# One projection of four, its square and its rotation moved to a later place in each visit of a six-layer network

## The chip, the cores and the metric

One core of a Trainium2 chip runs the whole kernel. The core has four engines that compute, each with a queue of its own that runs in order: TensorE (PE, matrix products and transposes), VectorE (DVE), ScalarE (ACT) and GpSimdE (POOL); SyncE (SP) starts transfers. They wait for each other by semaphores. The metric is the device time of one execution in microseconds (us).

## The reference

Four blocks, one after another, with a layer norm behind each: a causal attention, a mixture of experts, a local attention with top-k, and a network of six layers. The change touches only the network, on 16 sequences of 256 tokens and 128 channels:

```
for i in range(DEPTH):                                # DEPTH = 6
    x = attn_layer(shift_tokens(x), Wqkv[i], q_scale[i], k_scale[i], Wo[i]) + x
    x = ffn_layer(shift_tokens(x), ln_g[i], ln_b[i], W1[i], b1[i], W2[i], b2[i]) + x

def attn_layer(x, Wqkv, qs, ksc, Wo):                 # 16 heads of 64
    q, k, v = split(x @ Wqkv)
    q = l2norm(q) * qs;  k = l2norm(k) * ksc
    q = q * cos * scale + rotate_half(q) * sin * scale        # k likewise with 1 / scale
    out = local_attention(q, k, v)                    # windows of 32, one looked back
    return out @ Wo

def ffn_layer(x, g, bln, W1, b1, W2, b2):
    a, gate = split(layernorm(x) * g + bln @ W1 + b1)
    return a * gelu(gate) @ W2 + b2
```

## The kernel before

The network is `l1_network`. Everything stays in SBUF: the activations transposed (`XS`, channels by tokens), the weights of the layer at hand. Work goes in visits: `visit(l, b, j, ...)` is one layer l, one sequence b, one half j of 128 tokens (a tile). A layer has 16 x 2 = 32 visits, six layers have 192. Each engine has its own `visit`, which writes out by hand in which order it does its share; nothing else schedules the work.

A visit is a software pipeline over three tiles. For the tile that `ahead(b, j)` names (two half-sequences further) it makes the query and key projections and what follows from them. For the tile that `turned(b, j)` names (the next) it turns the normed queries and keys. For the tile (b, j) itself it makes scores and exponentials, and for the tile that `earlier(b, j)` names (the one before) it weighs the values, turns the result, multiplies by `Wo` and adds to the residual.

The projection of a tile comes in four chunks of 512 columns: chunks 0 and 1 are keys, 2 and 3 queries. Chunk c passes these steps:

- TensorE: `project_qk` (lines 2098 to 2103), one product of 128 x 128 by 128 x 512 in fp32, which the trace shows as two matmuls. It writes the PSUM bank c % 2, so chunk 2 waits until chunk 0 is rotated, and chunk 3 until chunk 1 is (line 2100).
- ScalarE: `square` (2353 to 2356) into `n_sq`.
- VectorE: `rotate` (2499 to 2505) into `n_tt`, after the square; `sum_squares` (2507 to 2514) sums the squares of two chunks, 0 and 1 or 2 and 3.
- GpSimdE: `add` (1999 to 2006) puts the rotary products together in `n_pre`. When both halves of a sequence have their sums of squares, in visits with j = 1, `inverse_norms` (2008 to 2035) makes the inverse norms by Newton steps; then `norm` (2037 to 2043) writes `n_nq` in four parts, which TensorE turns by `turn_qk` (2110 to 2114, called turn(0) to turn(3) below) and ScalarE copies to `n_qkT`.

The attention of the earlier tile passes `weigh` (2163 to 2176) on TensorE, `norm_output` on VectorE, `turn_output` (2116 to 2120) on TensorE, two copies to `n_OT` on ScalarE (`copy_output`, 2371 to 2374), and `output` (2122 to 2127) on TensorE, which waits for both copies (line 2123). VectorE's `add_attention` (2546 to 2550) waits for `output`. The scores of (b, j) go to VectorE's `maxima` (maximum and subtraction), ScalarE's `exps`, and TensorE's `turn_weights`.

The feed-forward part of a pair of sequences is spread over four visits: raw turn and statistics in the visit with b even and j = 1 (`ff_turn`, `stats`), normalising in b odd, j = 0, two of three hidden products in b odd, j = 1, and the third and the output product in b even, j = 0 (`hidden`, `ff_out`, VectorE's `gated`, `add_ff`).

Of the kernel before, what the change touches and what calls it, by code (L numbers as in the profile page):

```python
# [1666 lines left out]
def l1_network(nc, env, weights, consts):  # L1667
# [75 lines left out]
    with ExitStack() as ctx:  # L1743
# [336 lines left out]
        def _(pe):  # L2080
# [161 lines left out]
            def visit(l, b, j, at, first, last):  # L2242
# [19 lines left out]
                def project(c):  # L2262
                    if proj:
                        if (qb, qj) == (NB, 0):
                            pe.wait_ge(s_wq[c], 16 * (l + 2))
                        project_qk(tile, qb % NB, qj, c)
# [29 lines left out]
                if back:  # L2296
                    for f in range(2):
                        turn_output(g - 1, f, bank("o", eb, ej, f))
                project(2)
                if back:  # L2300
                    if (eb, ej) == (0, 0):
                        pe.wait_ge(s_wo, 16 * (l + 1))
                    output(g - 1, ej, bank("y", eb, ej, 0))
# [11 lines left out]
                    else:  # L2315
                        ff_out(Q, bank("out", p, 0, 0))
                turn(1)
                project(3)
                turn(2)
                turn(3)  # L2320
                if ff and b % 2 and j == 1:
                    hidden(Q, 1, g)

# [26 lines left out]
        def _(act):  # L2350
# [71 lines left out]
            def visit(l, b, j, at, first, last):  # L2422
# [23 lines left out]
                if back:  # L2446
                    for f in range(2):
                        copy_output(g - 1, ej, f, at["o", eb, ej, f][0])
                if proj:
                    square(tile, 2)  # L2450
                exps(g, 0)
                exps(g, 1)
                copy(0)
# [9 lines left out]
                    copy_raw(Q)  # L2463
                copy(1)
                if proj:
                    square(tile, 3)
                copy(2)
                copy(3)
                if ff and b % 2 and j == 1:
                    gelu(Q, 1)  # L2470

# [15 lines left out]
        def _(dve):  # L2487
# [114 lines left out]
            def visit(l, b, j, at, first, last):  # L2602
                N = l * NB + b
                g = 2 * N + j
                qb, qj = ahead(b, j)
                eb, ej = earlier(b, j)
                proj, back = qb < NB or not last, not (first and (b, j) == (0, 0))
                p = ff_pair(b, j)
                Q, ff = l * NG + p, not (first and p < 0)
                tile = 2 * (l * NB + qb) + qj  # L2610
                if ff and b % 2 == 0 and j == 0:
                    gated(Q, 1)
                if back:
                    norm_output(g - 1, ej)
                if ff and b % 2 == 0 and j == 0:
                    gated(Q, 2)
                if (qb, qj) == (NB, 0) and not last:
                    after(dve, s_t, 4 * tile)
                    tables(l + 1)
                if ff and b % 2 and j == 0:  # L2620
                    make_shift(Q)
                if proj:
                    rotate(tile, qj, 0)
                    rotate(tile, qj, 1)
                maxima(g, j)
                if proj:
                    rotate(tile, qj, 2)
                if back:
                    add_attention(g - 1, eb % NB, ej, at["y", eb, ej, 0][0])
                if proj:  # L2630
                    sum_squares(l * NB + qb, qb % 2, qj, 0)
                sum_exps(g, j)
                if ff:
                    if b % 2 and j == 1:
                        if p == 0:
                            dve.wait_ge(s_wf, W_F * (l + 1))
                        gated(Q, 0)
                    elif b % 2 == 0 and j == 1:
                        stats(Q)
                    elif b % 2 == 0:  # L2640
                        add_ff(Q, p % NG, at["out", p, 0, 0][0])
                if proj:
                    rotate(tile, qj, 3)
                    sum_squares(l * NB + qb, qb % 2, qj, 1)

# [167 lines left out]
```

## Time and profile before

| | |
|---|---|
| time, median of 3 runs (lowest, highest) | 4475.17 us (4471.74, 4476.09) |
| the profiled execution's own time | 4476.09 us |
| its span, first to last instruction | 4474.3 us |
| mean granted TensorE clock, share of full | 0.957 |
| busy: TensorE products, TensorE weight loads | 4011.1 us (90%), 2733.0 us (61%) |
| busy: VectorE, ScalarE, GpSimdE | 3350.9 us (75%), 2549.0 us (57%), 2263.7 us (51%) |
| `project_qk` (line 2101) | 1536 matmuls, mean 613 ns |
| `square` (line 2356) | 768, mean 599 ns |
| `rotate` (line 2503) | 768, mean 1219 ns |

A busy share is an average over the whole span, in which the first quarter is other blocks. A TensorE row's length runs to the modelled end of its last product, and the next step starts before that, so a step's cost in the queue is read from the start of one row to the start of the next. An idle time in square brackets at a row's end is that of the engine just before the row, with what ended it.

### The profile page before, as it was taken

The numbers are of one execution on the slowest core, as the hardware profiler recorded it, in microseconds if no ns is written. First come the engines' busy times: TensorE is split into PE (matmuls) and PEld (weight loads), VectorE is DVE, ScalarE is ACT, GpSimd is POOL, SyncE is SP. The second block draws the span as 40 slices with busy tenths as digits, with TensorE's granted clock in tenths as the row PEclk, the third lists the DMA queues.
The fourth block names the chain that finished last, engine by engine and source line by source line (L and its number), as shares of the span: only waits on it lengthen the run. The fifth ranks groups of instructions, "written<-read, shape, count | busy, mean of one in ns | idle before, by whom it ended". The sixth has DMA issues, their size and how long they took to land. (4 is left out here: it accounts for less than half of the span.)

```text
span 4474.3 us, 176762 instructions
## 1 busy us (share of the span) xinstructions
PE 4011.1 (90%) x69459; PEld 2733.0 (61%) x69459; DVE 3350.9 (75%) x6660; ACT 2549.0 (57%) x5258; POOL 2263.7 (51%) x3052
## 2 busy tenths in 40 slices
PE   7999549677999999999999999999999999999995
PEld 5777326564666666666666666666666666666663
DVE  4767341677888887888788887888878888888884
ACT  4777434123566665666566665666656666656662
POOL 0000000104766666666566666666666666667661
PEclk9999669798999999999999999999999999999998
DMA  1000004002222222222222222222222222222221
GB/s 43 5 5 3 1 22 103 7 0 63 66 57 61 62 79 61 62 57 61 71 69 62 58 63 73 66 61 58 61 74 66 62 57 65 75 64 60 60 60 28
DMA packets 457941, 238.77 MB, mean 53 GB/s; under 512 B 42374, under 2 KB 448340, under 8 KB 457172
## 3 DMA queue, kind: packets, MB, share of 16 engines
q1 hardware_dynamic: 457172, 228.08, 19.6%
q8 instruction: 536, 8.78, 0.8%
q14 instruction: 233, 1.91, 0.1%
HBM read 32.92 MB, written 2.10 MB: 8 GB/s over the span
## 5 line engine op out<-in xcount | busy, mean ns | idle before, releaser
L2006 POOL TENSOR_TENSOR n_pre<-n_tt 128x512 f32<-128x512 f32 x768 | 967.8, 1278 | 851.8 <-DVE n_tt L2503 830.8
L2503 DVE TENSOR_TENSOR n_tt<-n_pp,n_rot 128x1024 f32<-128x1024 f32 x768 | 921.1, 1219 | 114.2 <-ACT n_sq L2356 105.0
L2101 PE MATMUL n_pp<-n_wqkv,XS 128*128 128x512 f32 x1536 | 787.4, 613 | 10.0 <-DVE n_tt L2503 7.4
L2042 POOL TENSOR_TENSOR n_nq<-n_pre,n_rn 128x512 f32<-128x512 f32 x768 | 777.7, 1045 | 31.1 <-POOL n_rn L2029 24.3
L2356 ACT ACTIVATE n_sq<-n_pp 128x512 f32<-128x512 f32 x768 | 459.8, 599 | 534.3 <-PE n_pp L2101 530.9
L2368 ACT COPY n_qkT<-n_pp 128x512 f32<-128x512 f32 x768 | 432.8, 593 | 243.8 <-PE n_pp L2113 241.3
L2113 PEld LDWEIGHTS n_pp<-ident,n_nq 128*128 128x128 f32 x3072 | 355.6, 141 | 204.4 <-issue 168.7
L2512 DVE TENSOR_REDUCE n_ss<-n_sq 128x16 f32<-128x1024 f32 x384 | 466.3, 1214 | 5.8
L2113 PE MATMUL n_pp<-ident,n_nq 128*128 128x128 f32 x3072 | 440.8, 275 | 27.0 <-DVE XS L2583 16.6
L2125 PEld LDWEIGHTS n_pp<-n_OT,n_wo 128*128 128x128 f32 x3072 | 357.4, 191 | 153.3 <-ACT n_OT L2374 151.6
L2519 DVE TENSOR_REDUCE n_nm<-n_pS 128x8 f32<-128x512 f32 x384 | 246.7, 684 | 198.7 <-PE n_pS L2147 198.6
L2125 PE MATMUL n_pp<-n_OT,n_wo 128*128 128x128 f32 x3072 | 388.4, 280 | 5.2 <-ACT n_OT L2374 3.7
L2106 PE MATMUL n_pp<-n_wqkv,XS 128*128 128x512 f32 x768 | 363.9, 596 | 0.0
L2374 ACT COPY n_OT<-n_pp 128x512 f32<-128x512 f32 x384 | 206.6, 589 | 254.4 <-PE n_pp L2119 252.8
L2101 PEld LDWEIGHTS n_pp<-n_wqkv,XS 128*128 128x128 f32 x1536 | 251.1, 193 | 159.8 <-issue 110.8
L2172 PE MATMUL n_pW<-n_Vx,n_ET 64*32 64x64 f32 x12288 | 291.3, 225 | 62.9 <-issue 62.8
L2172 PEld LDWEIGHTS n_pW<-n_Vx,n_ET 64*32 64x32 f32 x12288 | 250.5, 105 | 128.2 <-issue 128.0
L2172 PE MATMUL n_pW<-n_V,n_ET 64*32 64x64 f32 x12288 | 298.0, 226 | 30.2 <-issue 30.2
L2542 DVE TENSOR_TENSOR n_On<-n_pW,n_ri 128x512 f32<-128x512 f32 x384 | 246.4, 683 | 100.0 <-PE n_pW L2172 99.5
L2147 PE MATMUL n_pS<-n_qkT 64*32 64x64 f32 (+1 forms) x24576 | 284.5, 221 | 10.6 <-issue 9.5
L2147 PEld LDWEIGHTS n_pS<-n_qkT 64*32 64x32 f32 x24576 | 277.5, 105 | 24.7 <-issue 14.4
L2362 ACT COPY n_Vn<-n_pp 128x512 f32<-128x512 f32 x384 | 225.1, 586 | 108.0 <-PE n_pp L2106 108.0
(261 smaller groups left out, 7029.9 us busy)
## 6 DMA issues: line engine op xcount, KB each, us to landing
n_V<-n_Vn SPq DMA_DIRECT2D x768, 128.0 KB, 2.4
n_Vx<-n_Vn SPq DMA_DIRECT2D x384, 128.0 KB, 2.4
n_Vx<-n_Vn SPq DMA_DIRECT2D x576, 64.0 KB, 2.1
n_wqkv<-in_L_ffn_Wqkv SPq DMA_DIRECT2D x36, 256.0 KB, 2.9
e_w<-in_L_ffn_w SPq DMA_DIRECT2D x32, 256.0 KB, 2.9
m_Y<-e_ye SPq DMA_DIRECT2D x64, 64.0 KB, 2.1
n_wo<-in_L_ffn_Wo SPq DMA_DIRECT2D x6, 512.0 KB, 4.1
a_xs<-in_L_attn_x SPq DMA_DIRECT2D x16, 128.0 KB, 2.1
```

What stands on the lines that cost most here:

```text
L2006: nc.gpsimd.tensor_tensor(d, s[0], s[1][:, :, ::-1, :], ALU.add).then_inc(s_add, 1)
L2042: nc.gpsimd.tensor_tensor(nq[:, r, :].rearrange("p (h d) -> p h d", d=D), d, bcast(rn[:, j, t, 8 * half:8 * half + 8], 2, D), ALU.mult).th ...
L2101: nc.tensor.matmul(pp[:, c % 2, :], XS[:, b, j * P:(j + 1) * P], wqkv[:, t * I + 512 * half:t * I + 512 * half + 512], start=True, stop=Tr ...
L2106: nc.tensor.matmul(pp[:, bank, :], XS[:, b, j * P:(j + 1) * P], wqkv[:, 2 * I + 512 * half:2 * I + 512 * half + 512], start=True, stop=Tru ...
L2113: last = nc.tensor.transpose(pp[:, bank, g * P:(g + 1) * P], nq[:, r, g * P:(g + 1) * P], ident[:, :])
L2125: last = nc.tensor.matmul(pp[:, bank, 0:P], wo[:, k, :], OT[:, j, k % 2, k // 2, :], start=(k == 0), stop=(k == I // P - 1))
L2147: last = nc.tensor.matmul(pS[W * w:W * w + W, e, i * 2 * W + o:(i + 1) * 2 * W], qkT[r:r + D, 0, i, q:q + W], qkT[r:r + D, 1, i, lo:q + W] ...
L2172: last = nc.tensor.matmul(pW[W * w:W * w + W, f, o:o + D], ET[r:r + D, e, c, W * w:W * w + W], v[r:r + D, u, m, o:o + D], start=True, stop ...
L2356: nc.scalar.activation(sq[:, c, :], pp[:, c % 2, :], ACT.Square).then_inc(s_sq, 1)
L2368: nc.scalar.copy(qkT[:, t, 4 * half:4 * half + 4, j * P:(j + 1) * P], pp[:, bank, :].rearrange("p (g q) -> p g q", g=4)).then_inc(s_qkT, 1)
L2503: nc.vector.tensor_tensor(tt[:, c, :, :].rearrange("p s (h d) -> p s h d", d=D), bcast(pp[:, c % 2, :].rearrange("p (h d) -> p h d", d=D), ...
L2512: nc.vector.tensor_reduce(ss[:, u, j, t, :], sq[:, 2 * half:2 * half + 2, :].rearrange("p k (h d) -> p (k h) d", d=D), AX.X, ALU.add).then ...
```

## The change

In each visit `project(2)` moves on TensorE from between `turn_output` and `output` to between turn(1) and turn(2), where `project(3)` was, and `project(3)` moves behind turn(3). On ScalarE `square(2)` moves from ahead of `exps` to behind copy(1), and `square(3)` behind copy(3). On VectorE `rotate(2)` moves from between `maxima` and `add_attention` to just ahead of `rotate(3)`. GpSimdE and SyncE are as before. No instruction is added or removed.

```diff
@@ TensorE, visit
                 if back:
                     for f in range(2):
                         turn_output(g - 1, f, bank("o", eb, ej, f))
-                project(2)
-                if back:
                     if (eb, ej) == (0, 0):
                         pe.wait_ge(s_wo, 16 * (l + 1))
                     output(g - 1, ej, bank("y", eb, ej, 0))
...
                 turn(1)
-                project(3)
+                project(2)
                 turn(2)
                 turn(3)
+                project(3)
                 if ff and b % 2 and j == 1:
                     hidden(Q, 1, g)
@@ ScalarE, visit
                         copy_output(g - 1, ej, f, at["o", eb, ej, f][0])
-                if proj:
-                    square(tile, 2)
                 exps(g, 0)
                 exps(g, 1)
                 copy(0)
...
                 copy(1)
                 if proj:
-                    square(tile, 3)
+                    square(tile, 2)
                 copy(2)
                 copy(3)
+                if proj:
+                    square(tile, 3)
@@ VectorE, visit
                 maxima(g, j)
-                if proj:
-                    rotate(tile, qj, 2)
                 if back:
                     add_attention(g - 1, eb % NB, ej, at["y", eb, ej, 0][0])
...
                 if proj:
+                    rotate(tile, qj, 2)
                     rotate(tile, qj, 3)
                     sum_squares(l * NB + qb, qb % 2, qj, 1)
```

What this does to TensorE's queue around `output`, in a visit of the first layer (the difference; L2147 are the scores, L2119 is `turn_output`, L2101 a projection chunk, L2125 `output`, L2113 turn(0)):

```order
 L2147 MATMUL n_pS<-n_qkT 32x64 x64
 L2119 MATMUL n_pp<-ident,n_On 128x128 x8
-L2101 MATMUL n_pp<-n_wqkv,XS 128x512
 L2125 MATMUL n_pp<-n_OT,n_wo 128x128 x8
 L2113 MATMUL n_pp<-ident,n_nq 128x128 x4
```

The projection chunk between `turn_output` and `output` is gone. At the end of the same visit (L2101 the chunk that was third in the queue's order, L2113 turn(2) and turn(3), L2172 `weigh` of the next visit):

```order
 L2101 MATMUL n_pp<-n_wqkv,XS 128x512
 L2113 MATMUL n_pp<-ident,n_nq 128x128 x8
+L2101 MATMUL n_pp<-n_wqkv,XS 128x512
 L2172 MATMUL n_pW<-n_Vx,n_ET 32x64 x2
 L2172 MATMUL n_pW<-n_V,n_ET 32x64 x2
```

One chunk still stands ahead of the last turns, and the other now stands behind them, next to `weigh`. VectorE's queue in a visit with b even and j = 0, before, from the last subtraction of `maxima` on (L2503 `rotate`, L2549 and L2550 `add_attention`, L2512 `sum_squares`, L2531 and L2534 the sums of the exponentials, L2583 `add_ff`, L1866 waits):

```order
L2524 TENSOR_TENSOR n_E<-n_pS,n_nm 128x512
L1866 REGISTER_ALU x2
L2503 TENSOR_TENSOR n_tt<-n_pp,n_rot 128x1024
L2549 TENSOR_TENSOR XS<-n_pp,XS 64x128
L2550 TENSOR_TENSOR XS<-n_pp,XS 64x128
L1866 REGISTER_ALU
L2512 TENSOR_REDUCE n_ss<-n_sq 128x16
L2531 TENSOR_REDUCE n_rs<-n_E 128x8 x2
L2534 RECIPROCAL n_ri<-n_rs 128x16
L2583 SCALAR_TENSOR_TENSOR XS<-n_pp,n_b,XS 64x2x256 x2
L1866 REGISTER_ALU x2
L2503 TENSOR_TENSOR n_tt<-n_pp,n_rot 128x1024
```

And now, with each line number one lower (L2502 `rotate`, L2548 `add_attention`, L2511 `sum_squares`, and so on):

```order
L2523 TENSOR_TENSOR n_E<-n_pS,n_nm 128x512
L2548 TENSOR_TENSOR XS<-n_pp,XS 64x128
L2549 TENSOR_TENSOR XS<-n_pp,XS 64x128
L1866 REGISTER_ALU
L2511 TENSOR_REDUCE n_ss<-n_sq 128x16
L2530 TENSOR_REDUCE n_rs<-n_E 128x8 x2
L2533 RECIPROCAL n_ri<-n_rs 128x16
L2582 SCALAR_TENSOR_TENSOR XS<-n_pp,n_b,XS 64x2x256 x2
L1866 REGISTER_ALU x2
L2502 TENSOR_TENSOR n_tt<-n_pp,n_rot 128x1024
L1866 REGISTER_ALU x2
L2502 TENSOR_TENSOR n_tt<-n_pp,n_rot 128x1024
```

The rotation between the subtraction and `add_attention` has moved behind `add_ff`, so two rotations stand together there.

## Rows read from the trace of the kernel before

**Rows 1.** The page: busy us of each engine, share of the span, instructions.

```profile
PE 4011.1 (90%) x69459; PEld 2733.0 (61%) x69459; DVE 3350.9 (75%) x6660; ACT 2549.0 (57%) x5258; POOL 2263.7 (51%) x3052
```

**Rows 2.** TensorE's timeline: start, us, engine, line, operation, output<-input, count, idle before.

```profile
2502.17 0.25 PE L2172 MATMUL n_pW<-n_Vx,n_ET 64*32 64x64 f32 x2
...
2503.58 1.13 PE L2101 MATMUL n_pp<-n_wqkv,XS 128*128 128x512 f32 x2
...
2509.81 1.09 PE L2119 MATMUL n_pp<-ident,n_On 128*128 128x128 f32 x8
...
2526.46 1.09 PE L2119 MATMUL n_pp<-ident,n_On 128*128 128x128 f32 x8
2527.39 1.02 PE L2101 MATMUL n_pp<-n_wqkv,XS 128*128 128x512 f32 x2
2528.43 2.02 PE L2125 MATMUL n_pp<-n_OT,n_wo 128*128 128x128 f32 x16
2530.29 0.60 PE L2113 MATMUL n_pp<-ident,n_nq 128*128 128x128 f32 x4
...
2533.75 1.02 PE L2101 MATMUL n_pp<-n_wqkv,XS 128*128 128x512 f32 x2
2534.61 1.13 PE L2113 MATMUL n_pp<-ident,n_nq 128*128 128x128 f32 x8
2535.58 1.02 PE L2203 MATMUL n_pS<-n_xnT,n_w 128*128 128x512 f32 x2
```

**Rows 3.** Waits of TensorE, 1000 to 4400: waiter, releaser, us in total, times, longest.

```profile
PE n_pW L2172 <- issue: 93.0, 66, 3.3
PE n_pp L2113 <- DVE XS L2583: 16.6, 46, 0.4
PE n_pW L2159 <- ACT n_E L2378: 12.7, 47, 1.2
```

**Rows 4.** VectorE's timeline, same stretch.

```profile
2504.16 1.22 DVE L2503 TENSOR_TENSOR n_tt<-n_pp,n_rot 128x1024 f32<-128x1024 f32 x1
...
2508.69 2.34 DVE L2503 TENSOR_TENSOR n_tt<-n_pp,n_rot 128x1024 f32<-128x1024 f32 x2
2510.96 1.27 DVE L2519 TENSOR_REDUCE n_nm<-n_pS 128x8 f32<-128x512 f32 x2
...
2530.49 0.28 DVE L2549 TENSOR_TENSOR XS<-n_pp,XS 64x128 f32<-64x128 f32 x1 [0.18 <-PE n_pp L2125]
```

**Rows 5.** ScalarE's timeline, same stretch.

```profile
2527.21 1.07 ACT L2374 COPY n_OT<-n_pp 128x512 f32<-128x512 f32 x2 [1.67 <-PE n_pp L2119]
2528.45 0.60 ACT L2356 ACTIVATE n_sq<-n_pp 128x512 f32<-128x512 f32 x1 [0.17 <-PE n_pp L2101]
```

**Rows 6.** TensorE's timeline in the last visits.

```profile
4369.97 2.02 PE L2125 MATMUL n_pp<-n_OT,n_wo 128*128 128x128 f32 x16 [0.87 <-ACT n_OT L2374]
4372.86 0.63 PE L2113 MATMUL n_pp<-ident,n_nq 128*128 128x128 f32 x4 [0.86 <-POOL n_nq L2042]
```

**Rows 7.** VectorE's timeline in the last visits.

```profile
4372.03 0.28 DVE L2549 TENSOR_TENSOR XS<-n_pp,XS 64x128 f32<-64x128 f32 x1 [1.44 <-PE n_pp L2125]
```

**Rows 8.** GpSimdE's timeline in three visits with j = 1.

```profile
2527.37 4.05 POOL L2042 TENSOR_TENSOR n_nq<-n_pre,n_rn 128x512 f32<-128x512 f32 x4 [0.25 <-POOL n_rn L2029]
...
2597.04 4.05 POOL L2042 TENSOR_TENSOR n_nq<-n_pre,n_rn 128x512 f32<-128x512 f32 x4 [0.25 <-POOL n_rn L2029]
...
4371.67 4.05 POOL L2042 TENSOR_TENSOR n_nq<-n_pre,n_rn 128x512 f32<-128x512 f32 x4 [0.24 <-POOL n_rn L2029]
```

**Rows 9.** TensorE's timeline in the second of them.

```profile
2598.54 0.60 PE L2113 MATMUL n_pp<-ident,n_nq 128*128 128x128 f32 x4
```

**Rows 10.** Short windows: window, us, five engines' busy us, PEclk (granted), DMA, GB/s.

```profile
4366.00:4374.00 8.00, 6.15 (x171) 5.45 (x172) 4.37 (x9) 3.31 (x6) 5.73 (x15) 1.00 0.44 113
...
1860.00:1862.00 2.00, 2.00 (x4) 0.92 (x4) 1.56 (x3) 0.60 (x1) 1.25 (x5) 0.67 0.03 8
1862.00:1864.00 2.00, 2.00 (x3) 0.71 (x3) 1.52 (x2) 0.60 (x1) 1.26 (x5) 0.50 0.00 0
```

## The prediction, written before the changed kernel ran

> **What bounds the kernel now.** I read the page first, then TensorE's timeline over one ordinary visit, then the waits of TensorE over all six layers, and last the other engines' timelines beside it. A visit is one pass of the body for one half-sequence (b, j); the network has 6 x 32 = 192, and they fill the span from about 1110 to 4400 us, so 17.1 us each.
>
> The page gives TensorE 4011.1 us of 4474.3, VectorE 3350.9, ScalarE 2549.0, GpSimdE 2263.7 [rows 1]. A busy share says little for a pipelined TensorE, so the timeline decides. There its steps stand end to start: turn_output at 2526.46, project(2) at 2527.39, output at 2528.43, turn(0) at 2530.29; later project(3) at 2533.75, turn(2) and turn(3) at 2534.61, the next step at 2535.58 [rows 2]. The waits agree: over 3400 us the largest are 93.0 us of "issue" inside weigh (the engine waited for nothing that the profile shows), 16.6 us for VectorE's feed-forward addition and 12.7 us for the exponentials [rows 3]. So in most visits TensorE sets the pace and has nearly nothing idle.
>
> The exception is the visit with b even and j = 1, where VectorE also makes the feed-forward statistics. Neither its rotations at 2504.16 and 2508.69 nor the maxima at 2510.96 have a wait in front; the two rotations end where the maxima start [rows 4]. TensorE had gone on from the scores to turn_output at 2509.81 [rows 2]. From such a visit to the next, VectorE sets the pace.
>
> **The change, part by part.** No instruction is added or removed. On each of three engines chunk 2 moves later and chunk 3 is put behind the last turns; GpSimdE's order is untouched. Durations are of the profiled execution (4476.09 us itself; the median, 4475.17, is 0.9 below, too little to matter).
>
> *project(2) loses its place in the shadow of a copy.* output may start only when ScalarE has copied both halves of the turned output: 2527.21 for 1.07, so to 2528.28 [rows 5]. TensorE's last turn ends its turn in the queue at 2527.39, and output starts at 2528.43 [rows 2]. The 1.04 us between them hold project(2) today. Without it output starts no earlier. The trace has the very case: the last visits have no projection left, and there output waits 0.87 us for the copy [rows 6]. In its new place project(2) takes its own time in the queue, which is 0.86 us, from project(3) at 2533.75 to the next turn at 2534.61 [rows 2]. Nothing stands idle there to take it. The bounds of this term are 0 (all of it lands in gaps that exist) and 0.86 us; I take 0.86, as the rows of the new place are end to start. It exists in 188 visits: 192 less the first, which has no earlier tile, and the last three, which project nothing. 47 of these are the visits that VectorE paces, so 141 x 0.86 = 121 us.
>
> *VectorE waits where it rotated.* Between the maxima and the attention addition it now rotates chunk 2, and then waits 0.18 us for output [rows 4]. Without the rotation it waits 1.44 us, as it does in a last visit [rows 7]. The rotation comes later at its full length, so where VectorE paces a visit, 1.44 - 0.18 = 1.26 us is added. 47 x 1.26 = 59 us. Bounds: 0.86 (TensorE's own addition is the least) and 1.44.
>
> *The chain of the norms starts later.* With j = 0 the second sum of squares lets GpSimdE make the inverse norms and norm the next tile, and turn(0) of the j = 1 visit needs the first part. That sum needs project(3), which now comes after turn(2) and turn(3): 2535.58 - 2534.61 = 0.97 us later, seen from the next visit's turns. What slack is there? Of the four parts normed from 2527.37 in 4.05 us [rows 8] the first is ready near 2528.38 (a quarter), and turn(0) starts at 2530.29 [rows 2]: 1.91. In another visit the parts start at 2597.04 [rows 8], the first is ready near 2598.05 and turn(0) starts at 2598.54 [rows 9]: 0.49. The hand-over itself: start 4371.67 [rows 8], ready 4372.68, the waiting turn(0) at 4372.86 [rows 6]: 0.18. So the slacks are 1.73 and 0.31, and the waits after the change 0 and 0.97 - 0.31 = 0.66. I take half of the 48 visits of b odd, j = 1 at each: 24 x 0.66 = 16 us. The other 48 visits with j = 1 are those that VectorE paces, and a TensorE wait of this size hides under the 1.26 above (the rotations there come after the statistics). Bounds: 0, and 0.97 in all 96, 93 us.
>
> *What gets better.* square(2) no longer stands ahead of the exponentials, nor ahead of the table load that precedes them where a Gelu came before. The 12.7 us of waits for the exponentials [rows 3] should mostly go: I take -10 us; bounds 0 and -12.7.
>
> *What I cost at nothing.* Banks: project(2) and (3) need rotations 0 and 1, done long before. project(0) and (1) of the next visit need rotations 2 and 3, now later: rotation 3 is done after the product's 1.02 [rows 2], the square's 0.60 [rows 5] and its own 1.22 [rows 4], 2.84 us and some 0.15 for hand-overs, so 3.0 after project(3) starts. project(1) starts 0.86 + 1.41 (weigh, from 2502.17 to project(0) at 2503.58 [rows 2]) + 0.86 = 3.13 after it. That cover is 0.1 us thin. Where it fails each missing 0.1 us costs up to 19 us in all. GpSimdE is busy for 51% of the span [rows 1], and its queue is passed by nothing. The value copies and SyncE's moves depend on project_v, which keeps its place.
>
> Sum: 121 + 59 + 16 - 10 = 186; 4476 + 186 = 4662, stated as 4665.
>
> One rule weighed against this. The page's busy shares are 61% for weight loads, 75% for VectorE [rows 1]. The Trainium skill (Perfetto Trace Analysis, Identifying the Most-Contended Engine) says that matmul occupancy is a poor measure of TensorE's headroom and that weight-load occupancy should stand for it; by that VectorE would be the most contended engine here and TensorE would have room. By that rule the result is rival B below. This trace speaks against it: TensorE's steps stand end to start [rows 2], and it is VectorE that waits for output, 0.18 us [rows 4].
>
> **The rivals.**
>
> A. *The displaced work lands in existing idle time.* For it: 93.0 us of "issue" idle inside weigh and 16.6 + 12.7 us of waits [rows 3], which a slower pace could absorb if they are a matter of elapsed time (instructions that arrive late, a result that would be ready by then). Against it: they sit in a few visits, not beside the new places. If 93.0 goes: 4662 - 93 = 4569; if half: about 4615.
>
> B. *VectorE sets the pace everywhere.* Each of 188 visits pays 1.26 instead of 0.86: 188 x 1.26 + 16 - 10 = 243, so 4719. For it: the cover of only 0.1 us above. Against it: in the visit at 2526 to 2535 TensorE's steps have no gap for a wait on VectorE [rows 2].
>
> C. *The norm chain bites in all 96 visits, on TensorE's path*: 121 + 59 + 93 - 10 = 263, so 4739. For it: slack already down to 0.31 and, in the last visit, a wait of 0.86 [rows 6]. Against it: 1.73 in the other visit.
>
> D. *TensorE's clock falls.* After a stall of some 2 us in weigh the granted clock stood at 0.67 and then 0.50, the level of 1.2 GHz, for two slices of 2 us [rows 10], 4 us at about 0.58, a loss of 1.7 us. If half the 96 visits with j = 1 had that: +80, so 4742. Against it: the last visit, with idle times of 0.87 and 0.86 us close together, kept 1.00, the level of 2.4 GHz [rows 10].
>
> E. *Not slower.* TensorE is only apparently full, the moved projection is hidden, and the earlier attention addition, sums and exponentials pay: VectorE does the addition before the rotation, which releases bank and exponentials earlier, worth the 12.7 and 16.6 us of waits [rows 3]: 4447. It decides only if output starts earlier without the projection ahead of it; the 0.87 us wait of the last visits [rows 6] speaks plainly against that.
>
> **How the numbers follow.** Forecast 56%, its own range 4635 to 4695 (the absorbed part of 93.0 from below, C's share from above). A 13%, B 13%, C 7%, D 7%, E 4%. The range reaches to half of A below and takes in B, C and D's lower parts above: 4605 to 4740, leaving out the far side of A, E and the upper end of D. 0.2% is 9 us, about what a measurement of this kernel can tell from no change. Faster: 2%, same: 2% (both from E), slower: 96%.
>
> **What would show it.** TensorE should show about 188 waits of output for the copy of some 0.87 us (now in the last visits only), together 160 to 165 us, and its busy time should hardly change. VectorE should wait about 1.3 to 1.4 us before the attention addition in most visits. turn(0) should wait for GpSimdE in some tens of visits with j = 1, 16 to 60 us in all. The waits for the exponentials should all but vanish. The spacing of visits should grow by 0.9 us in three of four and by 1.3 in the fourth. I am wrong if output starts right behind the turns, if the idle time in weigh shrinks by as much as the new waits bring, or if project(0) or project(1) waits for a rotation in most visits (rival B), or if the granted clock falls below the 0.957 mean.

## The result and the profile after

The changed kernel takes 4599.48 us (median of 4 runs, 4594.91 to 4605.34), the kernel before 4475.51 (4 runs). The ratio is 1.028, with a 95% interval of 1.0262 to 1.0298: slower by 124 us. The forecast was 4665 in a range of 4605 to 4740, so the direction was right and the size too large: 190 us forecast, 124 measured, and the median 5.5 us below the range. The profiled execution spans 4603.8 us, 129.5 more than before.

The page of the changed kernel: the span, the busy line, the granted TensorE clock in 40 slices, and three TensorE groups with their busy time, mean, and the idle time ahead of them.

```profile
span 4603.8 us, 176762 instructions
...
PE 3985.8 (87%) x69459; PEld 2732.1 (59%) x69459; DVE 3360.7 (73%) x6660; ACT 2572.4 (56%) x5258; POOL 2266.0 (49%) x3052
...
PEclk9999579888999999999999999999999999999997
...
L2125 PE MATMUL n_pp<-n_OT,n_wo 128*128 128x128 f32 x3072 | 389.9, 280 | 164.9 <-ACT n_OT L2373 164.9
L2113 PE MATMUL n_pp<-ident,n_nq 128*128 128x128 f32 x3072 | 444.7, 276 | 82.1 <-POOL n_nq L2042 64.2
...
L2172 PE MATMUL n_pW<-n_Vx,n_ET 64*32 64x64 f32 x12288 | 286.9, 225 | 32.3 <-issue 32.3
```

TensorE's busy time fell although it does the same work (against [rows 1]), the idle time ahead of `output` (L2125) is 164.9 us, and the one ahead of the transposes of the normed queries and keys (L2113) 82.1. From the eleventh slice on, where the network runs, the granted clock is at 9 tenths or more in all but the last slice; over the same slices this line reads the same before, but for the last, so the clock's difference has to be read in finer slices (below).

TensorE's waits over the network, from 1000 to 4530 us of the span: who waited for whom, us in total, times, longest. They answer to [rows 3].

```profile
PE n_pp L2125 <- ACT n_OT L2373: 164.1, 191, 1.1
PE n_pp L2113 <- POOL n_nq L2042: 64.2, 68, 3.1
PE n_pW L2172 <- issue: 47.6, 53, 2.0
PE n_pp L2113 <- DVE XS L2582: 16.7, 46, 0.4
PE n_pp L2101 <- DVE n_tt L2502: 14.9, 29, 1.4
...
PE n_pW L2159 <- ACT n_E L2377: 2.1, 1, 2.1
```

Most of the waits that were predicted are there: 191 waits of `output` for the copy, 0.86 each (four of them were there before); 68 waits of turn(0) for the norms, with 64.2 us a little above the 16 to 60 forecast; the waits for the exponentials down from 12.7 to 2.1; few waits for a rotation (14.9 us). What I had not put into the sum is the third line: the issue waits inside `weigh`, idle time for which the profile names nobody, fell from 93.0 to 47.6 us. The spacing of visits did not come as forecast: it grew on average by 1.31 us from b even, j = 1 to the next, by 0.28 in the visit behind it, by 1.13 from b odd, j = 1, and fell by 0.09 from b even, j = 0, where 1.3 in one and 0.9 in each of the other three was expected.

One visit of TensorE's timeline, with b odd and j = 1, the counterpart of [rows 2]:

```profile
2575.72 1.09 PE L2119 MATMUL n_pp<-ident,n_On 128*128 128x128 f32 x8
2577.68 2.02 PE L2125 MATMUL n_pp<-n_OT,n_wo 128*128 128x128 f32 x16 [0.87 <-ACT n_OT L2373]
2579.54 0.60 PE L2113 MATMUL n_pp<-ident,n_nq 128*128 128x128 f32 x4
2579.98 1.04 PE L2159 MATMUL n_pW<-ident,n_E 128*128 128x128 f32 x8
...
2582.57 0.60 PE L2113 MATMUL n_pp<-ident,n_nq 128*128 128x128 f32 x4
2583.01 1.02 PE L2101 MATMUL n_pp<-n_wqkv,XS 128*128 128x512 f32 x2
2583.87 1.13 PE L2113 MATMUL n_pp<-ident,n_nq 128*128 128x128 f32 x8
2584.84 1.02 PE L2101 MATMUL n_pp<-n_wqkv,XS 128*128 128x512 f32 x2
2585.70 1.02 PE L2203 MATMUL n_pS<-n_xnT,n_w 128*128 128x512 f32 x2
```

`turn_output` at 2575.72 and `output` at 2577.68 are 1.96 us apart, as before (2526.46 to 2528.43, 1.97), now with 0.87 of it idle. turn(1) at 2582.57 to `project(2)` to turn(2) at 2583.87 is as before too; then `project(3)` at 2584.84 stands where `hidden` stood, and costs 0.86. VectorE in the same visit, the maxima and the attention addition:

```profile
2575.94 1.29 DVE L2518 TENSOR_REDUCE n_nm<-n_pS 128x8 f32<-128x512 f32 x2 [1.31 <-PE n_pS L2147]
...
2579.74 0.28 DVE L2548 TENSOR_TENSOR XS<-n_pp,XS 64x128 f32<-64x128 f32 x1 [1.32 <-PE n_pp L2125]
```

It waits 1.32 us for `output`, where it had waited 0.18 [rows 4]. In the visit after the next, GpSimdE's first normed part and the turn(0) that waits for it:

```profile
2617.79 4.05 POOL L2042 TENSOR_TENSOR n_nq<-n_pre,n_rn 128x512 f32<-128x512 f32 x4 [0.25 <-POOL n_rn L2029]
```

```profile
2618.98 0.63 PE L2113 MATMUL n_pp<-ident,n_nq 128*128 128x128 f32 x4 [1.12 <-POOL n_nq L2042]
```

This is a visit with b even and j = 1. The first of four parts is ready at about 2618.8, and turn(0) has waited 1.12 us; before, the two slacks shown were 1.73 and 0.31.

To see where the time went, I cut TensorE's timeline at the starts of its steps and summed each piece over 183 visits (all but the first and last few). "Turns" is from turn(1) to the start of `weigh`, with a projection or two in it.

| piece, us summed over 183 visits | before | after | difference |
|---|---|---|---|
| turn_output to output | 357.0 | 357.9 | +0.9 |
| output to turn(0) | 347.3 | 406.8 | +59.5 |
| turn(0) to turn_weights | 98.7 | 82.3 | -16.4 |
| turn_weights to turn(1) | 409.9 | 395.2 | -14.7 |
| turns: turn(1) to weigh | 534.2 | 688.2 | +154.0 |
| weigh to project(0) | 444.4 | 407.5 | -36.9 |
| project(0) to masks | 683.0 | 667.7 | -15.3 |
| masks and scores | 306.8 | 297.3 | -9.5 |
| sum | 3181.3 | 3302.9 | +121.6 |

The last three pieces hold no changed instruction, and together give 61.7 us back. They hold mainly two things: the issue waits (45.4 us less in `weigh`, 5.7 less in the scores) and time at the lower clock. Cut into slices of 2 us, the network before had 25 slices of 1650 with a granted clock under 0.8; the changed kernel has 2 of 1700. The row of one long stretch, before and after (window, length, five engines' busy us, granted clock, DMA share, GB/s):

```profile
2500.00:3000.00 500.00, 476.01 (x9477) 317.20 (x9478) 408.55 (x602) 301.17 (x536) 328.15 (x435) 0.99 0.25 64
```

```profile
2500.00:3000.00 500.00, 456.41 (x9116) 307.74 (x9114) 397.49 (x579) 296.77 (x521) 318.05 (x425) 1.00 0.24 63
```

The Trainium skill (TensorE: Matmul & The Clock Gate, "A second HAM failure mode: psum-queue depth-cycling") tells of a bf16 kernel in which frequent small idle times between groups of matmuls made the clock swing between its levels. Here 191 waits of 0.86 us did not: the clock is nearer 1.00 than before. The slow slices before go with the rarer and longer issue waits: they form 11 stretches (one of them in [rows 10]), and within 5 us ahead of each, or in it, stands an issue wait of 1.9 to 3.3 us. Both became fewer together; that the one made the other is an inference. The measurement decides.

### The profile page after: what moved, and what is told of

It reads as the page before. It is cut to its first block and busy times, and to the rows that moved or that the text cites. A ratio compares the mean times of both kernels' runs of the same rounds, so it can differ in the third digit from the quotient of the medians.

```text
span 4603.8 us, 176762 instructions
## 1 busy us (share of the span) xinstructions
PE 3985.8 (87%) x69459; PEld 2732.1 (59%) x69459; DVE 3360.7 (73%) x6660; ACT 2572.4 (56%) x5258; POOL 2266.0 (49%) x3052
## 5 line engine op out<-in xcount | busy, mean ns | idle before, releaser
L2502 DVE TENSOR_TENSOR n_tt<-n_pp,n_rot 128x1024 f32<-128x1024 f32 x768 | 917.6, 1219 | 204.3 <-ACT n_sq L2355 198.3
L2101 PE MATMUL n_pp<-n_wqkv,XS 128*128 128x512 f32 x1536 | 778.2, 606 | 15.9 <-DVE n_tt L2502 14.9
L2125 PE MATMUL n_pp<-n_OT,n_wo 128*128 128x128 f32 x3072 | 389.9, 280 | 164.9 <-ACT n_OT L2373 164.9
L2113 PE MATMUL n_pp<-ident,n_nq 128*128 128x128 f32 x3072 | 444.7, 276 | 82.1 <-POOL n_nq L2042 64.2
L2113 PEld LDWEIGHTS n_pp<-ident,n_nq 128*128 128x128 f32 x3072 | 350.3, 141 | 271.8 <-issue 231.2
L2125 PEld LDWEIGHTS n_pp<-n_OT,n_wo 128*128 128x128 f32 x3072 | 359.4, 192 | 204.3 <-ACT n_OT L2373 201.8
L2511 DVE TENSOR_REDUCE n_ss<-n_sq 128x16 f32<-128x1024 f32 x384 | 466.2, 1214 | 5.8
L2106 PE MATMUL n_pp<-n_wqkv,XS 128*128 128x512 f32 x768 | 361.0, 592 | 0.0
L2172 PEld LDWEIGHTS n_pW<-n_Vx,n_ET 64*32 64x32 f32 x12288 | 249.1, 105 | 182.3 <-issue 182.3
L2101 PEld LDWEIGHTS n_pp<-n_wqkv,XS 128*128 128x128 f32 x1536 | 247.6, 190 | 164.4 <-issue 80.4
L2172 PE MATMUL n_pW<-n_Vx,n_ET 64*32 64x64 f32 x12288 | 286.9, 225 | 32.3 <-issue 32.3
L2172 PE MATMUL n_pW<-n_V,n_ET 64*32 64x64 f32 x12288 | 293.0, 226 | 15.3 <-issue 15.3
L2147 PEld LDWEIGHTS n_pS<-n_qkT 64*32 64x32 f32 x24576 | 276.2, 105 | 16.0 <-issue 5.5
L2147 PE MATMUL n_pS<-n_qkT 64*32 64x64 f32 (+1 forms) x24576 | 280.5, 221 | 4.3 <-issue 3.8
L2377 ACT ACTIVATE n_E<-n_E 128x512 f32<-128x512 f32 x384 | 232.4, 629 | 84.9 <-DVE n_E L2523 84.3
```

What stands on the lines that cost most here:

```text
L2101: nc.tensor.matmul(pp[:, c % 2, :], XS[:, b, j * P:(j + 1) * P], wqkv[:, t * I + 512 * half:t * I + 512 * half + 512], start=True, stop=Tr ...
L2106: nc.tensor.matmul(pp[:, bank, :], XS[:, b, j * P:(j + 1) * P], wqkv[:, 2 * I + 512 * half:2 * I + 512 * half + 512], start=True, stop=Tru ...
L2113: last = nc.tensor.transpose(pp[:, bank, g * P:(g + 1) * P], nq[:, r, g * P:(g + 1) * P], ident[:, :])
L2125: last = nc.tensor.matmul(pp[:, bank, 0:P], wo[:, k, :], OT[:, j, k % 2, k // 2, :], start=(k == 0), stop=(k == I // P - 1))
L2147: last = nc.tensor.matmul(pS[W * w:W * w + W, e, i * 2 * W + o:(i + 1) * 2 * W], qkT[r:r + D, 0, i, q:q + W], qkT[r:r + D, 1, i, lo:q + W] ...
L2172: last = nc.tensor.matmul(pW[W * w:W * w + W, f, o:o + D], ET[r:r + D, e, c, W * w:W * w + W], v[r:r + D, u, m, o:o + D], start=True, stop ...
```

## The experiments

**Chunk 2 alone.** Only `project(2)`, `square(2)` and `rotate(2)` move; `project(3)` stays ahead of turn(2).

```diff
                         turn_output(g - 1, f, bank("o", eb, ej, f))
-                project(2)
                 if back:
...
                 turn(1)
+                project(2)
                 project(3)
                 turn(2)
```

> Only chunk 2 moves, with its square and rotation: project(2) stands between turn(1) and project(3), which keeps its place ahead of turn(2). My theory after the result: the uncovered projection costs 0.86 us a visit (164 us of waits of output for the copy), and 45 us of issue waits inside weigh and 22 us of half clock go because more time passes between the scores and weigh, wherever it stands. Then this kernel loses nothing of that gain and drops only the waits of turn(0) for the norms (64 us in the changed kernel, here about 10): 4545 to 4575, issue waits in weigh near 48. Rival P: the gain came from project(3) standing right ahead of weigh; then issue waits stay near 93 and the time is 4600 or more.

Measured: 4545.78 us against 4486.22 for the kernel before on the same chip, ratio 1.0127 (1.0106 to 1.0149). That is 60 us more, where the theory had 70 to 100. Each run below has its own kernel before beside it on its chip, and its ratio is to that. TensorE's waits:

```profile
PE n_pp L2125 <- ACT n_OT L2374: 164.1, 191, 1.1
PE n_pW L2172 <- issue: 53.7, 46, 1.9
PE n_pp L2113 <- POOL n_nq L2042: 30.8, 61, 2.2
```

The waits of `output` are all there, the issue waits in `weigh` fell by 39 us, although `project(3)` was not moved. By pieces: turns +119.4, output to turn(0) +30.4, the two pieces of the exponentials and of `turn_weights` -31.3, the last three -52.5; sum +66.7. Rival P, that its place ahead of `weigh` brings the relief, falls. The norm waits are 31 us rather than 10, probably because rotation 3 now stands behind rotation 2 (the third run has the same order on VectorE, and 44). The turns cost 119 and not 157 (183 x 0.86). With two projections between turn(1) and turn(2) the wait for the feed-forward addition (16.6 us listed before) is covered: in the visits with b even, j = 0, where it stood, the turns grew by 0.28 us each in place of 0.86, which is 26 of the 38 us.

**Chunk 3 alone.** `project(3)` and `square(3)` go behind turn(3) and copy(3), the rest stays.

```diff
                 turn(1)
-                project(3)
                 turn(2)
                 turn(3)
+                project(3)
```

> Only chunk 3 moves, behind turn(3) and copy(3); project(2), its square and its rotation stay. No projection is uncovered, so no wait of output (under 5 us) and almost no extra time between scores and weigh. My theory: the norm chain starts 0.97 us later, turn(0) waits some 50 us in all, issue waits in weigh stay near 93: 4500 to 4525. Rival P (place ahead of weigh): issue waits fall to about 48 and the time is 4440 to 4475.

Measured: 4609.44 us, ratio 1.0273 (1.0248 to 1.0298). Both theories missed: this half alone costs as much as the whole change. The waits name why.

```profile
PE n_pp L2113 <- ACT n_qkT L2368: 60.7, 95, 0.9
PE n_pp L2113 <- POOL n_nq L2042: 57.6, 63, 2.4
PE n_pp L2113 <- DVE XS L2583: 56.2, 46, 1.2
PE n_pW L2172 <- issue: 51.8, 54, 1.5
PE n_pp L2113 <- ACT n_xnT L2399: 27.8, 47, 0.7
...
PE n_pp L2125 <- ACT n_OT L2374: 2.0, 3, 0.9
```

The turns now follow each other directly and find their banks not yet free: turn(2) waits 56.2 us for the feed-forward addition (16.6 before) and 27.8 for the copy of the normed input, turn(3) 60.7 us for ScalarE's copies of earlier turns. In the timeline, turn(1) and turn(2) in one row, and then turn(3) with its wait:

```profile
2586.99 1.04 PE L2113 MATMUL n_pp<-ident,n_nq 128*128 128x128 f32 x8
2588.76 0.65 PE L2113 MATMUL n_pp<-ident,n_nq 128*128 128x128 f32 x4 [0.74 <-ACT n_qkT L2368]
```

So `project(3)` at its old place had been a cover as well, for waits of which the list of the kernel before showed only 16.6 us, because they were covered. In the changed kernel `project(2)` takes that place, and only one of two covers is lost. The sum had that right without saying why. By pieces: turns +145.8, output to turn(0) +57.0, the last three -74.3. The issue waits fell here too, to 51.8, with idle time and not work between the scores and `weigh`.

**Squares and rotation of chunk 2 alone**, TensorE's order as before.

```diff
@@ ScalarE, visit
-                if proj:
-                    square(tile, 2)
                 exps(g, 0)
...
                 if proj:
+                    square(tile, 2)
                     square(tile, 3)
@@ VectorE, visit
-                    rotate(tile, qj, 2)
...
+                    rotate(tile, qj, 2)
                     rotate(tile, qj, 3)
```

> TensorE as before; only square(2) moves behind the exponentials (to copy(1)) and rotate(2) beside rotate(3). My theory: the exponentials' wait in the 48 visits behind a table load goes (about 0.5 us each, -24), and VectorE waits 1.3 us for output in each visit, which counts only where VectorE paces (b even, j = 1), at most 59 us: 4490 to 4510. Rival: VectorE's lateness there is made up in the next visit, whose end TensorE sets; then 4450 to 4475.

Measured: 4527.78 us, ratio 1.0097 (1.0077 to 1.0116), so 42 us slower than its own kernel before; my theory had +15 to +35.

```profile
PE n_pW L2172 <- issue: 96.5, 62, 2.7
PE n_pp L2113 <- POOL n_nq L2042: 44.4, 56, 1.7
PE n_pp L2101 <- DVE n_tt L2502: 34.4, 35, 1.4
```

The exponentials' wait is gone from the list. Rotation 3 now waits behind rotation 2, so that turn(0) waits 44.4 us for the norms and `project(0)` and (1) 34.4 us for rotations; pieces +43.6 and, in `weigh` to `project(0)`, +39.2. All 35 of these rotation waits stand behind a visit with b even, j = 1. So VectorE's lateness there is paid, as the theory had it and its rival not; the norm waits, which the theory had left out, bring the time above its range. The issue waits stayed at 96.5.

**The changed kernel with one Newton step instead of three** (the inverse norms are less exact).

```diff
-    NORM_STEPS, STATS_STEPS = 13, 2 * TG
+    NORM_STEPS, STATS_STEPS = 5, 2 * TG
...
-                for it in range(3):
+                for it in range(1):
...
-                    if it < 2:
+                    if it < 0:
```

> The changed kernel with one Newton step of the inverse norms instead of three (the norms are less exact), so GpSimdE's chain is about 3.9 us shorter and turn(0) cannot wait for it. If all 64 us of those waits lie on the path: about 4535. If the half of them in visits that VectorE paces is hidden, as I had said: about 4565. If all are made up elsewhere: 4595.

Measured: 4520.15 us, ratio 1.0076 (1.0056 to 1.0096), where the changed kernel had 1.028. In the control below the same edit gives the kernel before 0.9969. So 1.028 - 1.0076 - 0.0031 = 1.7%, about 77 us, belongs to the norm waits in the changed kernel, give or take some 13 us by the three intervals; by pieces, output to turn(0) falls from 406.8 to 339.9, by 67, and by 7 in the control. Norm waits are no longer listed:

```profile
PE n_pp L2125 <- ACT n_OT L2373: 164.0, 191, 1.1
PE n_pW L2172 <- issue: 48.8, 51, 2.0
```

The norm waits lie on the path whole, those in the visits that I had called VectorE's too: from b even, j = 1 to the next the spacing was 15.37 before, 16.68 in the changed kernel and 15.94 here. These spacings are net of the issue waits that went, and so do not tell what the moved product costs; the turns do, which grew by 0.86 us in this visit, here and in the changed kernel.

**The kernel before with one Newton step**, the control: the same edit on the kernel before.

> The kernel before with one Newton step instead of three (less exact norms): the control of the run of the changed kernel with one step. turn(0) waits 8.7 us for the norms now, so 4465 to 4475. If it gains 25 us or more, the shorter chain helps in another way too, and the changed kernel's gain of some 80 us is not its norm waits alone.

Measured: 4455.74 us against 4470.71, ratio 0.9969 (0.9957 to 0.9982), 14 to 15 us faster, where 0 to 10 was expected. The listed norm waits were 8.7.

**More time between scores and weigh.** The kernel before, with the product of `project(3)` made twice.

```diff
+                if c == 3:
+                    nc.tensor.matmul(pp[:, c % 2, :], XS[:, b, j * P:(j + 1) * P],
+                                     wqkv[:, t * I + 512 * half:t * I + 512 * half + 512],
+                                     start=True, stop=True)
                 nc.tensor.matmul(pp[:, c % 2, :], XS[:, b, j * P:(j + 1) * P],
```

> The kernel before with the product of project(3) made twice in a row (0.86 us more TensorE work a visit, between turn(1) and turn(2), so between the scores and weigh; everything else in its place). Theory T (elapsed time between scores and weigh lets the instructions arrive and keeps the clock up): issue waits in weigh fall from 93 to about 50, half-clock time from 24 us to under 10, and the time is 4475 + 164 - 65 = about 4575, less if square(3)'s delay is hidden as now. Theory P (project(3) right ahead of weigh, already weak after the first runs) or no relation: 93 stays and the time is 4640.

Measured: 4542.24 us, ratio 1.0168 (1.0151 to 1.0185), 72 to 75 us more, for some 160 us of added work. The theory had 100 more, with issue waits of about 50. Issue waits in `weigh` and in the scores, and the exponentials' wait (the lines lie four lower in this kernel):

```profile
PE n_pW L2176 <- issue: 62.1, 51, 2.7
PE n_pW L2163 <- ACT n_E L2382: 11.3, 46, 0.6
PE n_pS L2151 <- issue: 4.5, 3, 1.9
```

By pieces: turns +122.1, `weigh` to `project(0)` -33.6, `project(0)` to masks -14.8, masks and scores -9.4: the last three give back 57.8 us, as in the changed kernel, with no projection moved. The turns grew by less than 157 as in the first run: the doubled product covers the wait for the feed-forward addition, which is no longer listed.

**The same time elsewhere.** The kernel before, with the product of the first half of `project_v` made twice, which is behind `weigh` and ahead of the scores.

```diff
+                if half == 0:
+                    nc.tensor.matmul(pp[:, bank, :], XS[:, b, j * P:(j + 1) * P],
+                                     wqkv[:, 2 * I + 512 * half:2 * I + 512 * half + 512],
+                                     start=True, stop=True)
```

> The kernel before with the product of project_v's first half made twice in a row: the same 0.86 us more TensorE work a visit, but behind weigh and ahead of the scores. If only time between the scores and weigh counts, issue waits in weigh stay near 93 and the time is 4475 + 164 = about 4640; if any longer visit does (the instructions of weigh arrive at a steady rate), they fall here too and the time is about 4575.

Measured: 4605.93 us, ratio 1.0307 (1.029 to 1.0324), 135 to 137 us more.

```profile
PE n_pW L2176 <- issue: 81.2, 54, 3.5
...
PE n_pS L2151 <- issue: 6.2, 5, 2.2
```

`project(0)` to masks +155.7, `weigh` to `project(0)` only -5.0. The issue waits in `weigh` are at 81.2. They are lower than in any of the seven profiles with no time added (89.9 to 101.4 between 1100 and 4400 us), but far above the 62.1 of the run before this. 0.86 us in this place costs nearly twice what it does between scores and `weigh`; part of that is the feed-forward addition, which it does not cover.

**The code shifted.** The kernel before with 64 small products once ahead of the first visit.

```diff
+                for i in range(64):
+                    nc.tensor.matmul(pS[0:W, 0, 0:2 * W], eye[0:D, 0:W], win[0:D, 1, :], start=True, stop=True,
+                                     skip_group_check=True)
```

> The kernel before with 64 small extra products once ahead of the first visit, so that every later TensorE instruction lies some 128 instructions further on. Theory T: a weak effect of any sign, issue waits 80 to 105, time 4465 to 4490. Theory L (the waits depend on where the instructions lie, so any reordering changes them by chance): issue waits in weigh change by 30 us or more.

Measured: 4468.48 us, ratio 0.9987 (0.9971 to 1.0002): no difference clear of noise.

```profile
PE n_pW L2172 <- issue: 89.9, 65, 2.5
PE n_pS L2147 <- issue: 17.6, 26, 2.2
```

89.9 us in `weigh` against 93.0, 17.6 in the scores against 9.5. Where the instructions lie changes little, by the one shift tried, so rival L falls as a cause of 45 us.

**Can a part of the change pay?** Three kernels keep TensorE's order and move `square(2)` behind the exponentials only where a table load precedes them (b even, j = 0). The first:

```diff
+                late = b % 2 == 0 and j == 0
-                if proj:
+                if proj and not late:
                     square(tile, 2)
...
                 copy_weights(g, 1)
+                if proj and late:
+                    square(tile, 2)
@@ VectorE, visit
                 sum_exps(g, j)
+                if proj and late:
+                    rotate(tile, qj, 2)
```

> The kernel before with one thing of the change kept where it pays: in visits with b even and j = 0 (where the table load stands before the exponentials) square(2) goes behind the copies of the weights and rotate(2) behind the sums of the exponentials. TensorE's order is that of before. My theory: the 48 waits for the exponentials go, with the half of their cost that the list of waits does not show: 0.41 us from turn(0) to turn_weights and 0.14 behind it, 0.55 x 47 = 26 us, so about 4450. Rival: the gain is eaten by a later rotation 2 (VectorE then reaches the feed-forward addition later, for which turn(2) waits): 4465 to 4480.

Measured: 4489.65 us, ratio 1.0042 (1.0026 to 1.0057). The exponentials' wait is gone, and the wait of turn(2) for the feed-forward addition has grown from 16.6 to

```profile
PE n_pp L2113 <- DVE XS L2586: 43.7, 46, 1.0
```

The piece turn(0) to turn_weights lost 18.4 us and the turns gained 25.0. The rival's mechanism was right; with some 19 us lost the time is still above its range, and the rest is not explained.

The second keeps that and adds, in the visits with b odd and j = 0, `rotate(2)` behind the attention addition on VectorE:

```diff
-                if proj and not late:
+                if proj and not late and not (b % 2 and j == 0):
                     rotate(tile, qj, 2)
                 if back:
                     add_attention(g - 1, eb % NB, ej, at["y", eb, ej, 0][0])
+                if proj and b % 2 and j == 0:
+                    rotate(tile, qj, 2)
```

> As the kernel above, and in visits with b odd and j = 0 rotate(2) stands behind the attention addition instead of ahead of it, so that the turn of the normed feed-forward input does not wait for its bank: another 0.19 us x 47 = 9 us, about 4440 together. Rival: VectorE's wait for output in those visits is added to its late start there and TensorE gains nothing: as the kernel above, 4450.

Measured: 4493.76 us, ratio 1.0049 (1.0031 to 1.0067): nothing more gained. The piece turn_weights to turn(1) fell by 8.6 us, as expected, but the norm waits grew from 5.6 to 20.6 us.

The third puts `square(2)` directly behind the exponentials and `rotate(2)` directly behind the attention addition, for b even, j = 0 alone:

```diff
                 exps(g, 1)
+                if proj and late:
+                    square(tile, 2)
                 copy(0)
...
                     add_attention(g - 1, eb % NB, ej, at["y", eb, ej, 0][0])
+                if proj and late:
+                    rotate(tile, qj, 2)
```

> The kernel before, in visits with b even and j = 0 alone: square(2) directly behind the two exponentials and rotate(2) directly behind the attention addition (two runs ago they stood behind the copies of the weights and behind the sums, and turn(2)'s wait for the feed-forward addition grew from 16.6 to 43.7 us while the exponentials' wait went). Now VectorE's rotation fits in front of the sums. My theory: the exponentials' wait (12.7 us listed, 26 us in steps) goes, the feed-forward addition starts 0.2 us later (16.6 grows to about 26): 4450 to 4465. Rival: whatever is moved behind the exponentials there makes VectorE as late as before, and nothing is gained: 4470 to 4485.

Measured: 4498.46 us, ratio 1.0025 (1.0009 to 1.004). turn(2)'s wait is 42.2 us, as good as unchanged by the other place. The time is 11 to 12 us above the kernel before, whose median on this chip is 4486.75. No version tried beats the kernel before. What TensorE no longer waits for the exponentials it waits a little later, at turn(2), for VectorE's addition.

## Why the prediction was right in its direction and too high

*The uncovered projection: right.* 191 waits of `output` of 0.86 us, and the turns grew by 154.0 us over 183 visits, 0.84 each, against 0.86 forecast. The bounds were 0 and 0.86, and it came out at the upper one.

*VectorE's pace: wrong.* The step took 1.26 us for each of 47 visits in place of 0.86. The turns, in which TensorE's own product lands, grew by 0.86 us in each of those visits (b even, j = 1), and by 0.89, 0.75 and 0.86 in the three others, so these visits are like the rest. VectorE's lateness at the maxima of b odd, j = 0 is real, but already before the change TensorE waited there for VectorE only 5 times, 2.6 us in all. What such a lateness can cost shows in the third run, where VectorE's order is the late one and TensorE's is the old: 34.4 us at `project(0)` and (1). In the changed kernel 10.2 us of it are left, 25 waits, as the product that TensorE itself makes there gives VectorE time; the two do not add. Forecast 121 + 59 = 180 us, measured 154.

*The norm chain: right mechanism, undersized.* 16 us forecast, 59.5 measured in the piece output to turn(0), 64.2 listed; the run with one Newton step takes it away and gains 67. I had counted 24 of 96 visits, all with b odd, at 0.66 us each. 68 waited: 34 with b odd, j = 1, in which the piece grew by 30.3 us, and 31 with b even, j = 1, which I had thought hidden, and in which it grew by 29.1 (the other three stand ahead of the first visit). This error was of the opposite sign and hid part of the others.

*The exponentials: right, undersized.* -10 us forecast; the two pieces lost 16.4 and 14.7. The list of waits shows only the idle time of products (12.7), not the later start of the step behind it, and 8.6 of the 14.7 is the attention addition being earlier in the visits with b odd, j = 0, which frees the bank for the turn of the normed input; the second of the last three runs moves that alone and gains the same 8.6. As these three show, the gain is not one that can be had alone.

*The term that was missing: rival A's mechanism. This is the step that failed.* The sum puts the issue idle of 93.0 us at nothing. I named it as what could absorb the new waits, priced half of it at 4615, and gave it 13%, arguing that these waits were not beside the new places. They need not be. In the changed kernel, in both half-changes and with the doubled `project(3)` they fell to between 48 and 62 us; with the same time added on the other side of the scores they stayed at 81, with no time added on TensorE (the third run) at 96.5, and with shifted code at 90. So what counts is the time between the scores and `weigh`, whether it is spent waiting or working. The clock follows the same line. Between 1100 and 4400 us, 1650 slices of 2 us, the changed kernel and the half-changes have 2 to 8 slow slices, the doubled `project(3)` 15, and the doubled `project_v` 25, as many as the kernel before. The three pieces together gave 61.7 us back, which is nearly the whole difference of 66 between forecast and measurement; the other three errors (-26 for VectorE, +43 for the norms, -21 for the exponentials) cancel to -4, by luck.

Put together: 154 + 59.5 - 31.1 - 61.7 + 0.9 = 121.6 over 183 visits, against 186 forecast.

*The other rivals.* B, VectorE as the pace everywhere (4719), did not come: TensorE waited for a rotation 14.9 us in all, 29 times, so the cover of 0.1 us held in most visits. The Trainium skill's rule on TensorE's headroom (Perfetto Trace Analysis, Identifying the Most-Contended Engine), by which TensorE had room here, is not borne out: a 0.86 us product uncovered on TensorE cost 0.84. C was nearer than I had thought in count (68 of 96 visits), with less than a microsecond each. D had the wrong sign. E did not happen.

*What ends an issue wait.* "Issue" says only that the list names nobody, but the DMA queue of instructions, on the page of the kernel before, does. The second line is such a wait, from TensorE's timeline:

```profile
q8 instruction: 536, 8.78, 0.8%
```

```profile
2520.94 0.25 PE L2172 MATMUL n_pW<-n_Vx,n_ET 64*32 64x64 f32 x2 [1.65 <-issue]
```

A packet of 16 KB on this queue started at 2518.58 and took 0.95 us; it landed 1.41 us before TensorE went on. That is the rule: of the 61 issue waits over 0.5 us in `weigh` and the scores, 59 end 1.2 to 1.8 us behind the landing of such a packet, the median 1.41, where 9% of all moments lie so. In the changed kernel it is 49 of 50, with the doubled `project(3)` 50 of 51, with the doubled `project_v` 47 of 49. So TensorE waits here for its instructions, as far as the times can show it; no run delayed a load by itself. In the median the load had started 0.86 us before the idle time began in the kernel before and 0.80 with the doubled `project_v`, but 1.59 in the changed kernel and 1.29 with the doubled `project(3)`: it has a longer start, and less of it is left to wait for. What sets off a load, and so why time on the other side of the scores helps so little, is not settled.

## What to carry to other kernels

A projection between a producer and its consumer is a cover; before moving one, ask of every place it leaves what wait it hides, since a hidden wait shows in no list (moving chunk 3 alone cost 2.7%, most of it from waits of which the list showed 16.6 us). Before a slower engine is priced as the pace, ask whether the other engine waits for it anywhere in that stretch. And where the bottleneck has idle time that no engine is blamed for, look whether it ends behind an instruction load, and weigh how much of it time added upstream will take away: here a third of the added time came back.

## What the runs showed of the hardware

- TensorE's issue waits in a stretch of short products (`weigh`, 128 matmuls with their weight loads in 1.4 us) shrink by 31 to 45 us in 93 when 0.86 us passes between the scores, a stretch of the same kind, and `weigh`, and by 12 when it passes ahead of the scores. Seven profiles with no time added lie between 89.9 and 101.4.
- These waits end 1.2 to 1.8 us behind the landing of a 16 KB packet on the instruction queue: 59 of 61 in the kernel before, 49 of 50 in the changed one.
- 191 idle times of 0.86 us did not lower the granted clock (2 slices of 2 us in 1700 under 0.8); in the kernel before 25 of 1650 slices were under 0.8, in 11 stretches, each with an issue wait of 1.9 to 3.3 us close ahead of it or in it.
- A product made twice cost 72 to 75 us in one place of a visit and 135 to 137 in another, with the same 0.86 us of work each time.
